# The last batch's expert table by one-hot matmuls, and the shared network by batches of 512 tokens, spread over a written-out expert loop

## What was changed

The last batch no longer scatters. Its table entries are made by matmuls of one-hot matrices (slot by expert) on TensorE, token numbers first, then weights, and are added to the table that the first three batches scattered. The shared network works on whole batches of 512 tokens: 12 pairs (batch, third of the hidden width) of a gate and an up product, and 16 tiles of the down product. For it the transposed rows of the first three batches (x2T) are stored to DRAM in the attention loop and loaded again. Four pairs and two tiles run ahead of the experts, between the pieces of the last routing; the other 30 pieces run one in each of the first 30 expert steps. The 64 expert steps are written out instead of looped; the raw and split weights have three buffers each instead of four, the gathered rows three instead of five, the output rows four instead of five.

```diff
-        + [("logitsT", 0)] + [("k", 0)] * nxt + [("logits", 0)]
-        + [("k", 1), ("k", 2), ("k", 3), ("v", 0)] * nxt + [("pos", 0), ("pos", 1)]
+        + ([("logitsT", 0), ("k", 0), ("logits", 0), ("k", 1), ("k", 2), ("k", 3), ("v", 0), ("pos", 0), ("pos", 1)]
+           if more else [("logits", 0), ("logits", 1), ("pos", 0), ("tab", 0), ("tabw", 0)])
...
+LAST_ITEMS = ["ctx", "wo", "sg", "su", "sd"]
...
+    kept.sg, kept.su = [tuple(h[:, 0:3, :].rearrange("p c n -> p (c n)") for h in k) for k in (kT, ctxT)]
+    kept.sd = three(xnT)
+    kept.shidT = tuple(h[:, C:C + 3, :] for h in pT)
+    kept.x2T = {0: v, 1: v, 2: x2T, 3: x2T}
+    at_slot = [h[:, 0:3, :].rearrange("p c n -> p (c n)").rearrange("p (a s) -> p a s", s=CAP) for h in qT]
+    hot_tok = w[1][:, 1, 0:NT * K * E].rearrange("p (a e) -> p a e", e=E)
+    hot_w = [h[:, 0:3, :].rearrange("p c n -> p (c n)").rearrange("p (a h e) -> p a h e", h=2, e=E) for h in cx]
...
+                sp.wait_ge(group_taken, place(b, more, ("x2T", NT - 1)) + 1 + BANKS)
+                for n in range(2):
+                    sp.dma_start(x2T_kept[b, n], plain(x2T[n].rearrange("p c n -> p (c n)"))
+                                 ).then_inc(x2T_stored, 16)
...
+            act.wait_ge(x2T_stored, b * 32 + 32)
...
+                act.wait_ge(hot_ready, 1)
+                for i in range(NT):
+                    act.activation(hot_tok[:, i * K:(i + 1) * K, :], hot[:, i * K:(i + 1) * K, :], ACT.Copy,
+                                   scale=value[:, i:i + 1]).then_inc(hot_tok_ready, 1)
...
+        def last_routes(b, after):
...
+            hot_of = hot.rearrange("p (i k) e -> p i k e", k=K)
+            third = [products[k][:, 0:NT * E].rearrange("p (i e) -> p i e", e=E) for k in range(3)]
+            for k in range(3):
+                last = dve.tensor_tensor(third[k], hot_of[:, :, 2 * k, :], hot_of[:, :, 2 * k + 1, :], ALU.add)
+            link(last)
+            link(dve.tensor_tensor(chosen[:, :, :], third[0], third[1], ALU.add))
+            dve.tensor_tensor(chosen_b[:, :, :], chosen[:, :, :], third[2], ALU.add).then_inc(chosen_ready, 1)
+            two.dve_hid(dve, 1)
+            after(("pos", 0))
+            pos = bank_of(False, ("pos", 0))[:, 0:NT * E].rearrange("p (i e) -> p i e", e=E)
+            for i in range(NT):
+                last = dve.tensor_tensor(products[i][:, 0:K * E].rearrange("p (k e) -> p k e", e=E), hot_of[:, i, :, :],
+                                         pos[:, i, :].unsqueeze(1).to_broadcast([P, K, E]), ALU.mult)
+            link(last)
+            dve.nop().then_inc(group_taken, 1)
+            for i in range(NT):
+                last = dve.tensor_reduce(posk[:, i, :], products[i][:, 0:K * E]
+                                         .rearrange("p (k e) -> p k e", e=E), AX.X, ALU.add)
+            link(last)
+            for i in range(NT):
+                dve.tensor_tensor(at_slot[i // 2][:, (i % 2) * K:(i % 2 + 1) * K, :],
+                                  iota_s.unsqueeze(1).to_broadcast([P, K, CAP]),
+                                  posk[:, i, :].unsqueeze(2).to_broadcast([P, K, CAP]),
+                                  ALU.is_equal).then_inc(slots_hot, 1)
+            two.dve_low(dve, 1)
+            dve.wait_ge(kept.tab_loaded, 16)
+            after(("tab", 0))
+            added = bank_of(False, ("tab", 0))[:, 0:E]
+            dve.scalar_tensor_tensor(out=tmp[:, 0, :], in0=added, scalar=0.0,
+                                     in1=own[:, 0:1].to_broadcast([P, E]), op0=ALU.not_equal, op1=ALU.mult)
+            link(dve.tensor_tensor(tmp[:, 1, :], added, kept.tab[:, :, 0], ALU.add))
+            link(dve.tensor_tensor(kept.idx_all[:, 0:E], tmp[:, 1, :], tmp[:, 0, :], ALU.subtract))
+            dve.nop().then_inc(group_taken, 1)
+            dve.nop().then_inc(kept.idx_ready, 1)
+            two.dve_hid(dve, 2)
...
+            link(dve.tensor_tensor(hot, hot, weight_k[:, :, :].rearrange("p i k -> p (i k)").unsqueeze(2)
+                                   .to_broadcast([P, NT * K, E]), ALU.mult))
+            dve.nop().then_inc(hot_w_made, 1)
+            for n in range(2):
+                dve.wait_ge(hot_w_high, n + 1)
+                dve.tensor_tensor(hot_w[n][:, :, 1, :], hot[:, n * 2 * K:(n + 1) * 2 * K, :],
+                                  hot_w[n][:, :, 0, :].bitcast(F32), ALU.subtract).then_inc(hot_w_ready, 1)
+            two.dve_prologue(dve)
+            after(("tabw", 0))
+            sides = bank_of(False, ("tabw", 0))[:, 0:2 * E].rearrange("p (h e) -> p h e", e=E)
+            link(dve.tensor_tensor(tmp[:, 2, :], sides[:, 0, :], kept.tab[:, :, 1], ALU.add))
+            link(dve.tensor_tensor(kept.tab[:, :, 1], sides[:, 1, :], tmp[:, 2, :], ALU.add))
+            dve.nop().then_inc(group_taken, 1)
+            dve.nop().then_inc(kept.routed, 1)
...
+        def last_routes(b):
+            two.pe_gate(pe, 1)
+            for n in range(2):
+                claim(b, False, ("logits", n))
+                for i in (2 * n, 2 * n + 1):
+                    taken(b, False, ("x2T", i))
+                    for c in range(C):
+                        sides = gate[:, c, :, :].rearrange("p h e -> p (h e)")
+                        out = bank_of(False, ("logits", n))[:, cols(i % 2, 2 * E)]
+                        pe.matmul(out, x2T[0][:, c, cols(i)], sides, start=c == 0, stop=False)
+                        last = pe.matmul(out, x2T[1][:, c, cols(i)], sides, start=False, stop=c == C - 1)
+                last.then_inc(group_full, 1)
+            two.pe_up(pe, 1)
+            pe.wait_ge(chosen_ready, b + 1)
+            claim(b, False, ("pos", 0))
+            for i in range(NT):
+                pos = bank_of(False, ("pos", 0))[:, cols(i, E)]
+                pe.matmul(pos, ones[:, :], earlier[:, 0, :], start=True, stop=False)
+                for o in range(i):
+                    pe.matmul(pos, ones[:, :], chosen_b[:, o, :], start=False, stop=False)
+                last = pe.matmul(pos, before[:, :], chosen_b[:, i, :], start=False, stop=True)
+            last.then_inc(group_full, 1)
+            two.pe_gate(pe, 2)
+            two.pe_up(pe, 2)
+            claim(b, False, ("tab", 0))
+            pe.wait_ge(hot_tok_ready, NT)
+            for i in range(NT):
+                pe.wait_ge(slots_hot, i + 1)
+                for k in range(K):
+                    a = i * K + k
+                    last = pe.matmul(bank_of(False, ("tab", 0))[:, 0:E], at_slot[i // 2][:, a % (2 * K), :],
+                                     hot_tok[:, a, :], start=a == 0, stop=a == NT * K - 1)
+            last.then_inc(group_full, 1)
+            two.pe_gate(pe, 3)
+            two.pe_up(pe, 3)
+            two.pe_prologue(pe)
+            claim(b, False, ("tabw", 0))
+            for a in range(NT * K):
+                n = a // (2 * K)
+                if a % (2 * K) == 0:
+                    pe.wait_ge(hot_w_ready, n + 1)
+                last = pe.matmul(bank_of(False, ("tabw", 0))[:, 0:2 * E], at_slot[n][:, a % (2 * K), :],
+                                 hot_w[n][:, a % (2 * K), :, :].rearrange("p h e -> p (h e)"),
+                                 start=a == 0, stop=a == NT * K - 1)
+            last.then_inc(group_full, 1)
...
+RING = 3
+EO = 4
+PAIRS = [(b, m) for b in (0, B - 1, *range(1, B - 1)) for m in range(3)]
+LEAD_PAIRS = 4
+LEAD_TILES = 2
+TILES_OF = {b: [(b, i) for i in range(NT)] for b in range(B)}
+def shared_events():
+    events = []
+    for b in (0, B - 1, *range(1, B - 1)):
+        for n, pair in enumerate(PAIRS):
+            if pair[0] == b and n >= LEAD_PAIRS:
+                events += [("gate", n), ("up", n)]
+        events += [("down", tile) for tile in TILES_OF[b]]
+    return [e for e in events if e[0] != "down" or e[1] not in TILES_OF[0][:LEAD_TILES]]
+EVENT_AT = {k: event for k, event in enumerate(shared_events())}
+assert max(EVENT_AT) < E - 2
+FILLED_LAST = {("up", n): k for k, (kind, n) in enumerate(shared_events()) if kind == "up"}
+SETS = [("shared", tile) for tile in TILES_OF[0][:LEAD_TILES]]
+for _e in range(E):
+    SETS.append(("expert", _e))
+    if _e in EVENT_AT and EVENT_AT[_e][0] == "down":
+        SETS.append(("shared", EVENT_AT[_e][1]))
+SET_NO = {what: r for r, what in enumerate(SETS)}
...
+PIECES = [("gu", 0, 0), ("gu", 0, 1), ("gu", 1, 0), ("gu", 1, 1), ("dn", 0, 0), ("gu", 2, 0), ("gu", 2, 1),
+          ("dn", 1, 0), ("gu", 3, 0), ("gu", 3, 1)]
+LEAD = len(PIECES)
+for _e in range(E):
+    PIECES += [("gu", _e + 4, part) for part in range(2) if _e + 4 < E]
+    PIECES += [("dn", _e + 2, 0)] if _e + 2 < E else []
+PIECE_NO = {piece: n for n, piece in enumerate(PIECES)}
...
+        sp.wait_ge(kept.routed, 1)
+        load_dn(sp, 2)
+        load_gu(sp, 4)
+        load_dn(sp, 3)
+        load_gu(sp, 5)
+        load_dn(sp, 4)
+        load_gu(sp, 6)
+        for e in range(E):
+            if e == FILLED_LAST["up", 5] + 1:
+                sp.wait_ge(sup_full, 6)
```

(278 more changed lines are left out.)

679 lines of the change are left out of this document (288 added, 391 removed).

## The computation

```python
def _moe(x, gate_w, gate_up_proj, down_proj, shared_gate_w, shared_up_w, shared_down_w):
    scores = jax.nn.softmax(xf @ gate_w.T, axis=-1)
    topk_w, topk_idx = jax.lax.top_k(scores, K)
...
    buf_tok = jnp.full((E, CAP), T, jnp.int32).at[sorted_e, pos].set(sorted_tok, mode='drop')
    buf_w = jnp.zeros((E, CAP), x.dtype).at[sorted_e, pos].set(sorted_w, mode='drop')
    gx = xp[buf_tok]
    gu = jnp.einsum('ech,ehi->eci', gx, gate_up_proj)
    g, u = jnp.split(gu, 2, axis=-1)
    hid = jax.nn.silu(g) * u
    eo = jnp.einsum('eci,eih->ech', hid, down_proj) * buf_w[..., None]
    routed = jnp.zeros((T + 1, h), x.dtype).at[buf_tok.reshape(-1)].add(eo.reshape(-1, h))[:T]
    shared = jax.nn.silu(xf @ shared_gate_w.T) * (xf @ shared_up_w.T) @ shared_down_w.T
    return (routed + shared).reshape(b, s, h)
x = x + attention(layernorm(x), ctx)
x = x + _moe(layernorm(x), ...)
```

## The kernel as it stood

| | us |
|---|---|
| median of 3 runs | 888.42 |
| lowest, highest | 888.22, 889.88 |
| profiled execution, its own time | 890.74 |
| its span in the profile | 888.9 |
| TensorE busy | 792.7 (89%) |
| VectorE busy | 609.9 (69%) |
| ScalarE busy | 459.8 (52%) |
| GpSimd busy | 352.5 (40%) |

### Profiler output for the unedited kernel

The page is one execution under the profiler, slowest core; times in us unless marked ns, Lnnn a source line. Parts: engine busy times, 40 slices in busy tenths (PEclk is TensorE's granted clock), DMA queues, the critical chain, the costliest instruction groups (busy, mean ns, idle before and its releaser), DMA issues.

```text
span 888.9 us, 13403 instructions
## 1 busy us (share of the span) xinstructions
PE 792.7 (89%) x4032; PEld 674.5 (76%) x4032; DVE 609.9 (69%) x1299; ACT 459.8 (52%) x847; POOL 352.5 (40%) x290
## 2 busy tenths in 40 slices
PE   4999999899998999999277999999999999999940
PEld 3888878688786887887176889988889787888740
DVE  6337568566675586745667698988888788898810
ACT  4233332431514333331325688888888787887810
POOL 1001000751035510561366455656646656655430
PEclk9999999999999999999679999999999999999985
DMA  6832151322421234001851999999999999999858
GB/s 227 284 147 96 60 177 48 115 79 114 167 80 64 95 142 142 2 1 65 290 155 53 274 336 320 310 316 318 319 320 328 313 316 324 319 324 316 182 70 171
DMA packets 70893, 172.86 MB, mean 194 GB/s; under 512 B 11120, under 2 KB 11504, under 8 KB 67696
## 3 DMA queue, kind: packets, MB, share of 16 engines
q1 hardware_dynamic: 50224, 128.21, 42.8%
q0 software_dynamic: 20624, 44.14, 21.1%
HBM read 142.28 MB, written 38.70 MB: 204 GB/s over the span
## 4 chain that ended last, share of the span: by engine, by line
PE 58%; DMA 17%; DVE 10%; issue 6%; POOL 3%; ACT 3%; SPq 0%; DVEq 0%; POOLq 0%; ACTq 0%
PE bank L837 11%; PE bank L838 10%; PE bank L839 10%; DMA dn_raw<-down_in 8%; DMA out_rows<-eo,idx_all 4%; PE ps_gu L837 3%; PE ps_gu L839 3%; PE ps_gu L838 3%; DMA xg<-x_rows,idx_all 2%; POOL table L358 2%; DVE xn L630 2%; PE ps_xgT L1326 2%; PE bank L719 2%; PE scores L839 2%; PE scores L838 2%
## 5 line engine op out<-in xcount | busy, mean ns | idle before, releaser
L358 POOL DMA_INDIRECT table<-rows,slot x96 | 106.1, 1105 | 143.7 <-DVEq L644 115.9
L1207 DVE TENSOR_TENSOR gu_lo<-gu_raw,gu_hi 128x768 fp32r<-128x768 f32 x128 | 121.8, 952 | 0.3
L1130 ACT ACTIVATE gu_hi<-gu_raw 128x768 fp32r<-128x768 f32 x128 | 107.3, 842 | 7.5 <-DMA gu_raw<-gate_up_in 7.0
L1106 POOL DMA_INDIRECT out_rows<-eo,idx_all x38 | 64.7, 1702 | 112.6 <-DMA out_rows<-eo,idx_all 71.8
L837 PE MATMUL ps_gu<-gu_hi,xgT_hi 128*128 128x384 f32 x256 | 91.7, 358 | 0.0
L1090 POOL DMA_INDIRECT xg<-x_rows,idx_all x76 | 80.0, 1052 | 23.1 <-issue 21.9
L839 PE MATMUL ps_gu<-gu_hi,xgT_lo 128*128 128x384 f32 x256 | 86.2, 337 | 0.0
L838 PE MATMUL ps_gu<-gu_lo,xgT_hi 128*128 128x384 f32 x256 | 86.1, 336 | 0.0
L387 ACT ACTIVATE qT_hi<-bank 128x512 fp32r<-128x512 f32 x32 | 19.1, 598 | 120.2 <-PE bank L839 120.2
L1106 POOL DMA_INDIRECT second_sum<-eo,idx_all x38 | 67.4, 1773 | 25.7 <-issue 10.8
L1207 DVE TENSOR_TENSOR xgT_lo<-ps_xgT,xgT_hi 128x512 fp32r<-128x512 f32 x80 | 55.0, 689 | 25.6 <-ACT xgT_hi L1145 24.5
(11 more groups left out here) (176 smaller groups left out, 2281.8 us busy)
## 6 DMA issues: line engine op xcount, KB each, us to landing
gu_raw<-gate_up_in SPq DMA_DIRECT2D x128, 384.0 KB, 17.5
dn_raw<-down_in SPq DMA_DIRECT2D x64, 256.0 KB, 11.6
dn_raw<-down_in SPq DMA_DIRECT2D x64, 128.0 KB, 17.1
x_rows<-pbuf SPq DMA_DIRECT2D x17, 256.0 KB, 2.1
stage<-wqT_in SPq DMA_DIRECT2D x4, 1024.0 KB, 4.9
stage<-wkT_in SPq DMA_DIRECT2D x4, 1024.0 KB, 4.8
stage<-ctxT_in SPq DMA_DIRECT2D x4, 1024.0 KB, 5.5
stage<-wvT_in SPq DMA_DIRECT2D x4, 1024.0 KB, 5.5
```

The lines of the kernel that those rows point to most:

```text
L358: pool.indirect_dma_start(out=table, out_offset=bass.IndirectOffsetOnAxis(ap=slot[:, i, k:k + 1], axis=0), in_=rows[:, i, k, :], in_offset ...
L1106: pool.indirect_dma_start(out=(t["out"], second_sum)[r % 2], out_offset=rows_index(j, i), in_=eo[:, i % XG, :], in_offset=None, compute_op ...
L1130: act.activation(to_gu[0][:, gu_part(part)], gu_raw[:, slot, gu_part(part)], ACT.Copy).then_inc(weights_high, 1)
L1207: return dve.tensor_tensor(lo, x, hi.bitcast(F32), ALU.subtract)
```

## A guess before measuring

TensorE and the DMA were taken to bound the kernel together; 472 + 192 + 181 - 15 = 830 us for the last expert, plus 33 us for the end and perhaps 2 us for stores, gave about 864 us, between 849 and 882.

## Measured

Change in run time: +0.57%.

The kernel after the change takes 896.16 us (median of 15 runs, 891.99 to 899.20), the kernel before 890.74 us beside it (15 runs, 887.40 to 894.71). The ratio is 1.0057, with an interval of 1.0039 to 1.0076: about 5 us slower, where 864 us was forecast. The profiled execution has a span of 893.8 us.

What follows compares the result with a forecast made beforehand.

Steps and rivals of the forecast that it cites:

- start of the first expert's down product: Between attention and expert loop: first expert's down product starts about 472 us instead of 500.43, plus perhaps 2 us for stores.
- the first 30 steps: Expert loop, steps carrying shared work: TensorE sets the pace, 30 x 3.93 + 74 = 192 us.
- the last 34 steps: Expert loop, steps without shared work: the DMA sets the pace, 181 us, less some 15 us loaded ahead.
- last addition and final sum: After the last expert, at the kernel's end: these keep their 33 us.
- The routes on TensorE: Last batch's routing: one-hot products replace the scatter, indices near 452, weights near 465, down product about 472; gain some 28 us.
- The stores of x2T in the attention loop: Attention loop: storing the transposed rows to DRAM costs perhaps 2 us.
- The bytes of an expert: Expert loop: an expert's weights, a gather and an addition move 1.70 MB, or 5.3 us at 319 GB/s.
- What was loaded ahead: Last 34 expert steps: some 15 us of their 181 us DMA time is already loaded ahead.
- Two limits in turn: Expert loop: TensorE costs 192 us over the first 30 steps, the DMA 181 us over the last 34.
- The strongest way to the other side: First 30 expert steps: 44 additions at 5.1 us take 224 us instead of 192, about 896 us; slower given 0.09.

## Looking back

### Why the forecast failed

The main cause: the change starts the expert loop 21 us earlier but the loop then takes 25 us longer, because the shared pieces (30 pieces of the shared network: gate and up products of a batch, and down products of a tile) stand one in each of the first 30 expert steps. With the same pieces in every second step the kernel takes 868.70 us instead of 896.16, which is 2.6% faster than the kernel before. So the placement decides the sign of the outcome. The larger part of it are three places in which TensorE stands still for 3.9 us and then runs on at a lower clock, and of which the forecast had nothing: 17.3 us. One empty step in each of them is enough to turn the sign too: 878.89 us, a ratio of 0.9855 (0.9823 to 0.9886) to the kernel before.

The forecast was a sum, of 865 us by its terms, given as about 864. Against the profile of the changed kernel they stand so, in us:

| term | forecast | measured |
|---|---|---|
| start of the first expert's down product, with 2 us for the stores of x2T | 474 | 479.4 |
| the first 30 steps | 192 | 208.2 |
| the last 34 steps, with 15 us taken off for what is loaded ahead | 166 | 173.0 |
| last addition and final sum | 33 | 33.2 |
| from the profile's span to the median of the timed runs | 0 | 2.4 |

**The routes on TensorE: right in kind, and nearly in size.** The forecast put the indices at 452 us, the weights at 465 and the first expert's down product at about 472 us instead of 500. They came at 456.4, 468.4 and 479.4 in the changed kernel, and at 449.0, 461.1 and 472.0 once the load of the next batch's value weights (wv') was issued ahead of the stores of x2T.

**The stores of x2T in the attention loop: this term was mis-sized.** The forecast gave them 2 us. The changed kernel paid 7.9 us for them (with that load moved ahead of them it took 888.24 us), and not for their bytes, which are still moved then. The load of wv' was issued behind two 1 MB stores that themselves wait for the last x2T tile; it landed in 8.9 us instead of 5.5, and ScalarE waited 16.9 us for it over three batches. The Trainium skill (DMA: Bandwidth & Descriptors, Issuing engines are not separate DMA queues) says that transfers started by different engines run on the same 16 DMA engines and interleave. Here one queue issued all three, and the load needed 3.4 us more in the company of the stores, which fits shared engines; whether it interleaved with them or ran behind them is not shown.

**The first 30 steps: this is the step of the forecast that failed.** It read "the first 30 steps cost TensorE 30 x 3.93 + 74 = 192 us", a sum of work in which a wait counted for nothing. The work was right: the distance between the down products of two experts is 6.64 us with a gate or an up piece and 5.97 with a down piece, and 16 of the one and 14 of the other are 190 us. But three steps took 10.99, 11.67 and 11.95 us, and the first 30 took 208.2 us (479.4 to 687.6). These are the steps in which a batch's first down piece follows directly on its last up piece. That up product is turned into hidden rows by VectorE, then ScalarE, then VectorE again, each in the fixed order of its list. In the first such place the rows `shid` are ready at 519.89 us, but ScalarE splits that step's weights first and comes to them at 523.68, and VectorE makes the low part last, at 525.23. TensorE reaches the down piece at the end of the same step and stands still for 3.9 us:
```profile
519.21 0.68 DVE L1405 TENSOR_TENSOR shid<-ssilu,ps_sh 128x512 f32<-128x512 f32 x1
...
523.68 0.62 ACT L1320 ACTIVATE pT_hi<-shid 128x512 fp32r<-128x512 f32 x1
...
524.51 0.68 DVE L1385 TENSOR_TENSOR dn_hi<-dn_raw,dn_hi 64x512 fp32r<-64x512 f32 x1
...
525.23 0.69 DVE L1385 TENSOR_TENSOR pT_lo<-shid,pT_hi 128x512 fp32r<-128x512 f32 x1
...
525.98 0.50 PE L1066 MATMUL ps_dn<-xnT_hi,pT_hi 128*128 128x512 f32 x1 [3.90 <-DVE pT_lo L1385]
```
It is paid a second time in the clock. Windows of the changed kernel: behind the first wait; just before the second, the wait, and just behind it; behind the third (clock third from the end):
```profile
526.00:533.00 7.00, 7.00 (x27) 5.93 (x28) 0.95 (x2) 2.29 (x4) 2.09 (x2) 0.76 1.04 341
...
584.00:591.00 7.00, 7.00 (x39) 6.18 (x38) 5.61 (x10) 4.41 (x9) 3.23 (x3) 1.00 0.96 270
591.00:595.40 4.40, 0.55 (x5) 0.31 (x3) 4.21 (x8) 3.10 (x6) 1.37 (x1) 1.00 0.84 209
595.40:602.00 6.60, 6.55 (x25) 5.52 (x26) 1.02 (x2) 1.85 (x4) 1.28 (x1) 0.74 0.44 142
...
664.80:673.00 8.20, 8.10 (x28) 6.80 (x29) 1.12 (x4) 2.29 (x4) 2.22 (x2) 0.65 0.46 116
```
Behind a wait matmuls over 512 columns come 0.43 us apart for a while instead of 0.23, that is, at 1.2 instead of 2.4 GHz. The Trainium skill (TensorE: Matmul & The Clock Gate, What's actually happening) has these two levels and says that idleness brings the lower one and activity releases it; the trace agrees, with 1.00 ahead of the wait and 0.74 over the 6.6 us behind it. By these rows the three waits are 11.7 us, and the slow clock behind them, as an estimate, 7.0 x 0.24 + 6.6 x 0.26 + 8.2 x 0.35 = 6.3 us, together 18. With one empty step in each of the three places the waits were gone, and the kernel took 878.89 us, 17.3 us less.

**The bytes of an expert: right.** The forecast said 1.70 MB or 5.3 us a step where TensorE has less to do. The steps from the 31st on took 5.20 us on average (687.6 to 859.1), and without any piece in the loop the steps took 5.28 us each.

**What was loaded ahead: too large a credit.** The forecast took 15 us off the last 34 steps for what the DMA would have loaded ahead, and no row stood behind that number. These steps took 173.0 us, 7 more than forecast: of the 15 us, 8 came. The ring of buffers for the weights holds three experts, which limits what can be ahead; that this is the reason was not tested.

**Two limits in turn.** That TensorE bounds the first 30 steps and the bytes the last 34 was in the forecast, and so was its price, though it wasn't seen as one. The last 34 steps can't use TensorE's idle time, and the first 30 can't use the DMA's: there it moved 274 GB/s, while it moved 317 in the second part. With the waits taken out, the pieces spread over the whole loop gained another 10.2 us (878.89 against 868.70). The change also took a buffer from the ring of weights (three instead of four) and two from the gathered rows; no run gave them back, so their share is open. With three and the pieces spread, the DMA moved 307 to 320 GB/s, against 319 with four in the kernel before.

**The strongest way to the other side was not the one that came.** The forecast named the additions to the output, each waiting for the last but one, for a time of 896 us, which by chance is the time measured. In the changed kernel from 480 to 860 us GpSimd waited about 30 us for additions to land (9.0 + 7.9 + 6.7 + 6.4), and about 120 us for rows that ScalarE had still to write; in the kernel before it waited 73 us for additions. With the pieces spread out it waited 62 us for them, and yet the same 80 additions fit into a loop that is 28 us shorter. So they were not the bound.

**The account.** Moved load 7.9 us, three empty steps 17.3, the rest of the spreading 10.2: 35.4 us, of which the moved load and the spreading together gave back 31.6. They bring the changed kernel to 864.54 us. That this is nearly the forecast's number is in part luck: with the late load and the three waits gone but the pieces still in one half of the loop, as the forecast had them, about 871 us would be left (878.89 - 7.9, an estimate).

### What to carry to other kernels

When work of a second kind is put into a loop that one resource bounds with it and another without it, give each step the same share of it. Here three buffers did not carry an imbalance over thirty steps; over how many they would was not tried. Sum the waits as well as the work: for every new piece follow its result through the lists of the other engines, and leave a whole step between the piece that makes it and the piece that reads it. And look at what stands behind each new transfer on the queue that issues it: two harmless stores of 1 MB in each of three batches cost 8 us, because a load of 1 MB came after them.

### What the runs showed of the hardware

A wait of TensorE of 3.9 us cost about 5.8 us in all (17.3 us for three), because the granted clock was low for a while behind it. Behind the first wait it fell only after four matmuls over 512 columns 0.23 to 0.33 us apart, behind the third they came 0.43 us apart almost from the first. The mean granted clock was 0.76, 0.74 and 0.65 over the 7.0, 6.6 and 8.2 us behind the three waits. And the mixture of direct loads, gathers and accumulating stores held between 307 and 320 GB/s in stretches of 80 us when the pieces were spread evenly, and 314 to 317 GB/s where the bytes alone set the pace.
